# Loading the last tile of x from ScalarE's queue in a field-product kernel

### What does this kernel compute?

```python
def reference(r_inputs, L0_rec_bilinear_kernel):       # (512, 50, 32), (50, 32, 32), float32
    def _L0_rec_ref(inputs, bilinear_kernel, field_size, embedding_size):
        x = jnp.reshape(inputs, (-1, field_size, embedding_size))
        proj = jnp.einsum('bfe,feg->bfg', x, bilinear_kernel)
        out = proj[:, :, None, :] * x[:, None, :, :]
        B = x.shape[0]
        return out.reshape(B, field_size * field_size, embedding_size)
    return _L0_rec_ref(r_inputs, L0_rec_bilinear_kernel, 50, 32)
```

### What was edited?

Tiles 1 and 2 of x are still loaded from SyncE's queue ahead of the stores. Tile 3 gets a transfer and a semaphore of its own, issued by ScalarE ahead of its copy of lot 12. VectorE waits for it at field 150, TensorE at the lot that holds field 150.

```diff
--- before.py
+++ after.py
@@ -28,6 +28,7 @@
     ROW = F * E
     FIELDS = TILES * F
     HEAD = ROW // 2
+    LATE = (TILES - 1) * ROW
     lots = list(spans(LOTS))
     chunks = list(spans(CHUNKS))
     assert TILES * P == B and lots[-1][1] == FIELDS and chunks[-1][1] == FIELDS
@@ -69,6 +70,7 @@
         x_head_loaded = sem("x_head_loaded")
         x_tile_loaded = sem("x_tile_loaded")
         x_loaded = sem("x_loaded")
+        x_last_loaded = sem("x_last_loaded")
         w_head_loaded = sem("w_head_loaded")
         w_loaded = sem("w_loaded")
         ident_zero = sem("ident_zero")
@@ -88,7 +90,7 @@
                 sp.dma_start(x_sb[:, 0:HEAD], x_rows[:, 0:HEAD]).then_inc(x_head_loaded, 16)
                 sp.dma_start(x_sb[:, HEAD:ROW], x_rows[:, HEAD:ROW]).then_inc(x_tile_loaded, 16)
                 sp.dma_start(w_fields[:, 4:F, :], w_rows[:, 4:F, :]).then_inc(w_loaded, 16)
-                sp.dma_start(x_sb[:, ROW:TILES * ROW], x_rows[:, ROW:TILES * ROW]).then_inc(x_loaded, 16)
+                sp.dma_start(x_sb[:, ROW:LATE], x_rows[:, ROW:LATE]).then_inc(x_loaded, 16)
 
                 for c, (a, b) in enumerate(chunks):
                     if c >= IN_FLIGHT:
@@ -117,6 +119,8 @@
                 for a, b in pieces:
                     if a == F:
                         dve.wait_ge(x_loaded, 16)
+                    if a == (TILES - 1) * F:
+                        dve.wait_ge(x_last_loaded, 16)
 
                     while b > RING and freed <= chunk_of[b - 1 - RING]:
                         dve.wait_ge(stored[freed % IN_FLIGHT], times_stored(freed))
@@ -139,6 +143,9 @@
             def _(act):
                 act.dma_start(w_fields[:, 0:4, :], w_rows[:, 0:4, :]).then_inc(w_head_loaded, 16)
                 for n, (a, b) in enumerate(lots):
+                    if n == 12:
+
+                        act.dma_start(x_sb[:, LATE:TILES * ROW], x_rows[:, LATE:TILES * ROW]).then_inc(x_last_loaded, 16)
                     half = (n % 2) * 512
                     width = (b - a) * P
                     act.wait_ge(transposed, n + 1)
@@ -159,6 +166,8 @@
                         pe.wait_ge(x_tile_loaded, 16)
                     if a < F < b:
                         pe.wait_ge(x_loaded, 16)
+                    if a <= (TILES - 1) * F < b:
+                        pe.wait_ge(x_last_loaded, 16)
                     for i in range(b - a):
                         last = nc.tensor.transpose(xT_ps[:, half + i * P:half + (i + 1) * P],
                                                    x_sb[:, (a + i) * E:(a + i + 1) * E], ident[:, :])
```

### Where does the old version spend its time?

One profiled execution on the slowest core, in us unless ns is written; L12 is line 12 of the kernel. 1 busy time (PEld: TensorE's weight loads), 2 busy tenths in 40 slices (PEclk: granted clock), 3 DMA queues, 4 the chain that ended last, 5 costly groups with the idle time before them and its releaser, 6 DMA issues.

```text
span 394.0 us, 1569 instructions
## 1 busy us (share of the span) xinstructions
PE 142.2 (36%) x600; PEld 110.4 (28%) x600; DVE 339.3 (86%) x78; ACT 30.1 (8%) x52; POOL 0.7 (0%) x6
## 2 busy tenths in 40 slices
PE   5995443535253434434352524422522300000000
PEld 3873323324242423233242423322422300000000
DVE  3999999999999999999999999898988989893000
ACT  3121010100001010101010010100000000000000
POOL 0000000000000000000000000000000000000000
DMA  8999999999999999999999999999999999999995
GB/s 289 415 429 435 435 429 442 433 424 442 422 453 437 438 413 434 456 421 456 404 450 450 398 456 440 409 450 427 433 444 427 433 450 404 450 444 409 444 439 231
DMA packets 7398, 167.41 MB, mean 425 GB/s; under 512 B 2272, under 2 KB 2272, under 8 KB 3040
## 3 DMA queue, kind: packets, MB, share of 16 engines
q1 hardware_dynamic: 7248, 167.31, 98.9%
q10 hardware_dynamic: 144, 0.02, 0.0%
HBM read 3.48 MB, written 163.84 MB: 425 GB/s over the span
## 4 chain that ended last, share of the span: by engine, by line
DVE 48%; DMA 32%; issue 10%; PE 1%; SPq 0%; DVEq 0%
DVE ring L130 48%; DMA out_dram<-ring 31%; DMA x_sb<-in_r_inputs_dram 1%; PE proj_ps L177 1%; PE xT_ps L163 1%; SPq L97 0%; DVEq L125 0%; DVEq L122 0%
## 5 line engine op out<-in xcount | busy, mean ns | idle before, releaser
L130 DVE TENSOR_TENSOR ring<-x_sb,proj_ps 128x6400 f32<-128x6400 f32 (+3 forms) x78 | 339.3, 4422 | 20.0 <-DMA out_dram<-ring 13.4
L177 PE MATMUL proj_ps<-w_sb,xT 32*128 32x32 f32 x400 | 94.6, 396 | 168.7 <-DVE ring L130 168.7
L177 PEld LDWEIGHTS proj_ps<-w_sb,xT 32*128 32x128 f32 x400 | 88.9, 323 | 191.0 <-issue 190.6
L163 PE MATMUL xT_ps<-ident,x_sb 128*32 128x128 f32 x200 | 51.7, 414 | 4.4 <-DMA x_sb<-in_r_inputs_dram 4.4
L148 ACT COPY xT<-xT_ps 32x512 f32<-32x512 f32 (+2 forms) x51 | 28.8, 566 | 270.1 <-PE xT_ps L163 270.1
L163 PEld LDWEIGHTS xT_ps<-ident,x_sb 128*32 128x32 f32 x200 | 21.5, 128 | 13.8 <-issue 4.4
L148 ACT ACT_TABLE_LOAD x1 | 1.3, 1283 | 1.2 <-PEq L204 1.2
L109 POOL TENSOR_SCALAR_AFFINE_SELECT ident<-ident 128x128 f32<-128x128 f32 x1 | 0.3, 292 | 0.2 <-POOL ident L107 0.2
L107 POOL MEMSET ident<- 128x128 f32 x1 | 0.2, 204 | 0.3 <-POOLq L204 0.3
L204 POOL MEMSET const-bfloat16-1.0<- 128x1 bf16 x1 | 0.1, 101 | 0.0
L204 POOL MEMSET const-uint8-127<- 128x1 uint8 x1 | 0.1, 101 | 0.0
## 6 DMA issues: line engine op xcount, KB each, us to landing
out_dram<-ring SPq DMA_DIRECT2D x13, 7200.0 KB, 35.6
out_dram<-ring SPq DMA_DIRECT2D x3, 4000.0 KB, 16.9
out_dram<-ring SPq DMA_DIRECT2D x2, 5600.0 KB, 20.7
out_dram<-ring SPq DMA_DIRECT2D x6, 1600.0 KB, 10.3
out_dram<-ring SPq DMA_DIRECT2D x4, 2400.0 KB, 12.3
out_dram<-ring SPq DMA_DIRECT2D x3, 3200.0 KB, 14.1
out_dram<-ring SPq DMA_DIRECT2D x1, 6400.0 KB, 23.0
out_dram<-ring SPq DMA_DIRECT2D x1, 4800.0 KB, 18.1
```

Of the source, the lines that this page charges most:

```text
L130: nc.vector.tensor_tensor(out=ring[:, slot * ROW:(slot + fields) * ROW].rearrange("p (i j e) -> p i j e", i=fields, e=E), in0=x_sb[:, x_co ...
L163: last = nc.tensor.transpose(xT_ps[:, half + i * P:half + (i + 1) * P], x_sb[:, (a + i) * E:(a + i + 1) * E], ident[:, :])
L177: last = nc.tensor.matmul(proj_ps[:, bank + i * E:bank + (i + 1) * E], xT[:, half + i * P:half + (i + 1) * P], w_sb[:, f * E:(f + 1) * E], ...
```

### How fast was the old version?

| | |
|---|---|
| median of three runs | 396.27 us (395.84 to 396.47) |
| the profiled execution's own time | 396.05 us |
| its span | 394.0 us |
| VectorE busy | 339.3 us, 86% |
| TensorE busy | 142.2 us, 36% |
| ScalarE busy | 30.1 us, 8% |
| moved by DMA | 167.41 MB, mean 425 GB/s |
| first store issued | 7.97 us |
| tiles 1 to 3 of x: issued, size, to landing | 2.12 us, 2400.0 KB, 11.3 us |
| one half of tile 0 of x: size, shortest time to landing | 400.0 KB, 3.5 us |
| first weights (ScalarE's queue): size, to landing | 16.0 KB, 3.7 us |
| VectorE, one instruction of two fields | 3.48 us |

### What was predicted before the run?

The DMA engines were taken as the bound, one queue busy 98.9% of the span. Zero for the moved load plus 0.6 us taken for idle time gave 396.27 + 0.6 = 396.9 us, range 396.0 to 397.9 us.

### What happened to the run time?

The edit hardly moved the run time (+0.25%).

The changed kernel takes 397.06 us (median of 11 executions, 396.79 to 397.29), the kernel before beside it 396.18 us (11 executions, 395.84 to 396.75). The ratio is 1.0025, with a 95% interval of 1.0017 to 1.0033: slower by 0.9 us.

The account below looks back on a forecast made before the run.

Parts of the forecast that it names:

- The change removes no byte: Whole kernel: the same bytes move, so the end shifts only if transfers grow or the DMA engines go idle.
- The thinnest place: First two-field store, issued at 17.11 us: 1.4 us of backlog against 1.93 us taken, so 0.5 us idle.
- that part of the sum: Tile 3's load: 1.93 us saved ahead of the first store, 1.93 us paid at about 32.4 us; net zero.
- The engine that lags sets the end: Rival: the lagging DMA engine keeps its backlog while others idle; end at about 395.8 us; no separate chance given.
- the second queue fills gaps: Rival: the load on a second queue fills small gaps between stores; about 395.8 us; no separate chance given.

### Why the prediction held

**Main cause.** The load of tile 3 is dearer in its new place than in its old one: with the load left out the kernel took 394.65 us, so the load costs 1.4 to 1.5 us in front (396.04 and 396.18 us with it) and 2.4 us behind lot 11 (397.06 us with it). The difference is the 0.9 us. It has two parts of about the same size, since 0.82 MB cost 1.95 and 2.06 us where nothing else changed (an extra load of that size behind lot 11, and one in front, in the kernel before).

The first part is idle time. In front, the load had kept the DMA engines supplied while VectorE filled the first two-field slot, and so cost 0.5 us less than its bytes. Without it the engines ran dry: between 17 and 18 us they moved 224 GB/s, against 429 GB/s before, which is (429 - 224) / 429 = 0.5 us of transfers; the median one of the 16 engines waited 0.7 us, by the signals that each of them sends when its share of a store has landed. Nothing makes up for that, since the engines are busy from there until the first of them finishes, at 391.3 us.

The second part is slow packets. Behind lot 11 the load cost 0.5 us more than its bytes. The engines, busy throughout, moved 373 GB/s between 35 and 41 us and not 435, since 58 store packets of 12.8 KB took 0.6 to 0.9 us in place of 0.48 us. In the profiled execution this part is the larger one: on the median engine the load cost 2.8 us there, 0.9 us over its bytes.

With the load in a transfer of its own but ahead of the stores, both parts are gone and the kernel took 396.10 us. With single-field stores, which leave no idle time and had fewer slow packets, moving the load cost 0.2 us (396.82 to 396.98), give or take 0.3 us.

**How much of this was foreseen.** The forecast was a loss of 0.6 us, and 0.9 us was measured: inside the stated range, and with a ratio of 1.0025 just in the class "slower by over 0.2%", to which the prediction gave 0.32 and not its highest chance. The idle time was foreseen. The slow packets were not: their term stood at zero. That the sum came out near all the same is luck in part.

**"The change removes no byte, and nothing waits for the late load."** Right: the page shows 3.48 MB read and 163.84 MB written in both, and VectorE is busy for 339.3 us in both.

**"The thinnest place is the first store of two fields, and 0.5 us go idle there."** Right in place and size, with luck in the size. It was worked out as 1.4 us of backlog less 1.93 us of removed bytes. The backlog was the landing of that store before, 25.0 us, less the landing that an undisturbed store would have. For the latter the fixed part of a transfer was taken from a load, 2.6 us; the store landed 5.2 us after its issue with 3.85 us of bytes, so its fixed part was about 1.3 us. By that, the backlog comes to 2.7 us (7.9 less 5.2 us), more than was taken away, and no idle time would have followed. But that is the backlog of the slowest of 16 engines, which in the kernel before was 1.4 us behind the median one. The median engine ended the store of fields 4 and 5 at 23.6 us before and 22.0 us after, so it had 1.6 us, and those engines did run dry. So two errors of 1.3 us, in the fixed part and in taking the slowest engine for all, nearly cancelled. The Trainium skill, page "DMA: Bandwidth & Descriptors", section "Anatomy of one DMA", puts the fixed cost at about 2.0 us, fitted for DMAs that GpSimd issues. The two figures measured here, 2.6 and 1.3 us, lie on either side of it; as an estimate it would have given 17.11 + 2.0 + 3.85 = 23.0 us for the undisturbed landing and 2.0 us of backlog, and so no loss.

**"The load comes back and costs its 1.93 us there, so that part of the sum is zero."** This is the term that was too small, by 0.5 us in the times (2.4 us, 397.06 less 394.65) and by 0.9 us on the median engine of the trace. It is not the second queue: on the stores' queue at the same moment the kernel took 397.29 us, the stretch moved 352 GB/s, and all its slow store packets ran before the first packet of the load. Nor is it that any load amid stores is slow: an extra one at the same moment, with all of x loaded in front, cost 1.95 us at 426 GB/s. What sets the two apart is open. That run had more stores queued, it read bytes that had been read once before, and it wrote to another place in SBUF; a run that would separate these was not made.

**"The engine that lags sets the end, or the second queue fills gaps; then 395.8 us."** Neither came. Its first half does happen: with the load left out, one engine was 1.6 us behind the median one at field 3 and passed through the thin place without a wait (19.3 to 23.1 us, 3.8 us for 3.8 us of bytes). But that engine does not set the end. How far the slowest engine is behind at 22 us differs from one profiled kernel to another (0.1 us in the changed kernel, 1.4 us in the kernel before), and at the end it is about 3 us in both, because engines fall behind later as well. And there were no gaps to fill at 32 us, where the DMA share is 1.00. The Trainium skill, the same page, section "Queues, rings and completion order", says that an engine takes turns between queues packet by packet. The trace agrees: in the window from 35 to 37 us, 45 packets of the stores' queue and 24 of ScalarE's started. It won nothing, since the engines had no idle time there.

### What carries over to other kernels?

Where transfers bound the kernel and a load stands ahead of the stores, that load may be the backlog that carries the stores over the start; moving it later saves nothing and can leave the DMA engines dry. Before moving it, compare for each early store the time at which it is ready with the time at which the engines come free, for the typical engine, not only for the slowest one that a landing shows. Do not put the load down at its bytes in the new place either: here it cost 0.5 us more, at a DMA share of 1.00. And a cure needs a control: single-field stores closed the gap but made the kernel before slower by 0.8 us too, through one engine at 364 us, far from the stores that were changed.

### What did the runs show of the hardware?

- A stretch can be slow with the DMA engines busy all the time: 373 and 352 GB/s at a share of 1.00 and 1.02, since store packets of 12.8 KB took 0.6 to 0.9 us there in place of 0.48 us. The share alone doesn't show it; the GB/s column does. With the load on the stores' queue the slow store packets all came before the first packet of the load.
- The fixed part between issue and landing was 2.6 us for a load of 400 KB at the start and about 1.3 us for an undisturbed store of 1600 KB, 0.9 us of it before the first packet.
- The 16 engines don't keep together: in the kernel before, the last signal of a store came 1.4 us behind the median one at 21 us and 3.1 us behind it at the end (390.4 and 393.5 us). The changed kernel ended with 391.6 and 394.5 us, though its engines had been together at 22.1 us.
- Part of it goes with packets that are not the program's own DMAs. In each of the nine profiled kernels a 16 KB packet of queue q8 (kind instruction) ran at 26 to 27 us and took 0.9 to 1.0 us. In the changed kernel the slowest engine was 0.1 us behind the median one before it and 2.1 us behind after it, by the stores of fields 4, 5 and 8, 9. The 8 KB packet of q14 at 364 us, with 0.6 us of further lag, is another. No run took such a packet away, so that they are the cause is not shown.
